# Moving the linear layer's normalisation of batches 3 to 7 from VectorE to ScalarE

## The chip, the cores and the metric

The kernel runs on one core of a Trainium2 chip, as one program. A core has a matrix engine (TensorE, PE), a vector engine (VectorE, DVE), an activation engine (ScalarE, ACT), a general one (GpSimd, POOL) and a queue engine for transfers (SyncE, SP). Each works through its own list of instructions in order; semaphores order the engines against each other. The metric is the device time of one execution in microseconds (us).

## What is computed

Four residual blocks over eight batches of 256 tokens with 256 features, float32: softmax attention, a layer with ternary weights, a linear-attention layer and a gated layer. The change lies in the third, on a layer-normalised input:

```
x = x + _L0_attn_ref(_layernorm(x, axis=-1), ...)
x = x + _L0_ffn_ref(_layernorm(x, axis=-1), ...)
x = x + _L1_attn_ref(_layernorm(x, axis=-1), L1_attn_W_in, L1_attn_b_in, L1_attn_W_out, L1_attn_b_out)
x = x + _L1_ffn_ref(_layernorm(x, axis=-1), ...)

def _layernorm(x, axis=-1, eps=1e-05):
    m = jnp.mean(x, axis=axis, keepdims=True)
    v = jnp.var(x, axis=axis, keepdims=True)
    return (x - m) / jnp.sqrt(v + eps)

# _L1_attn_ref(X, ...)
QKV = jnp.einsum('bsd,ed->bse', X, W_in) + b_in
Q, K, V = jnp.split(QKV, 3, axis=-1)
Q, K = rope(Q, D // 2), rope(K, D // 2)
A = jnp.sum(feature_map(K) * V, axis=-2)
Y = A[:, None, :] * Q
Y = jnp.einsum('bsd,ed->bse', Y, W_out) + b_out
return Y + X
```

X, the normalised input, is needed three times: for Q and K, for the weighted sum that gives A, and in the residual.

## The kernel before

The program is written engine by engine: one function for each engine holds its instructions in the order in which they run, and every dependence is a semaphore that is waited for by hand. No scheduler moves anything. x stays on the chip throughout. A batch is two tiles of 128 tokens by 256 features (`ST = 2`), so an operation "on a batch" is often a pair of instructions, one for each tile. Products are made of a high and a low part of each operand: ScalarE copies a result out of a PSUM bank as the high part, VectorE subtracts that from the bank and writes the low part, and TensorE makes three passes.

The linear layer follows the attention layer; each engine has a function `linear(n)` that is called for n = 1 to 7 and works on several batches at once. In the order of TensorE in `linear(n)`:

- `linear_k(n)` (L892): the keys of batch n. It waits for the low part of the transposed input, `linear_x_lo(n)` (VectorE, L1783).
- `linear_sum(n-1)` (L921): the token sums of the batch before, from keys that were rotated, and from the input weighed by the keys' inverse norms (`weigh`, ScalarE, L1357).
- `linear_transpose(n+1)` (L882): the transposed input of the next batch; it waits for the semaphore `linear_xn_ready` (`s_ln`), that is, for `linear_apply(n+1)`.
- `linear_out(n-2)` (L935): the output product of batch n-2, added onto a residual that ScalarE has put into the PSUM bank bY. It waits for `linear_residual(n-2)` (L1306) by `pe.wait_ge(s_lres, n + 1)`, and for `linear_y(n-2)`.
- `linear_q(n)` (L907), and for n = 2 and 3 a piece of the ternary layer of batch 7.

ScalarE's `linear(n)` (L1379) runs, in this order: `linear_residual(n-2)` (x times scale plus bias into bY, L1312), `k_squares(n)` (L1354), `linear_x_hi(n+1)` (the high part, a line of the helper `hi`, L1119), `linear_y(n-1)` (L1377, which waits for `linear_out(n-2)`, since its tile yT is single), `weigh(n)` (L1361), `linear_q(n)` (the copy of the second half of q, L1369), and then a piece of other work: the high parts of the down weights for n = 1 (L1248), the ternary layer's last batch for n = 2 (L1290, L1294), sums over the weights' low parts for n = 3 to 6 (L1268). The next function's `linear_residual` comes behind that piece.

VectorE's `linear(n)` (L1827) runs for n = 2 to 6: `linear_apply(n+1)` (L1770), `q_products(n-1)` (L1809, L1812), the ternary piece, `k_copy(n)` (L1792), `k_cosine(n)` (L1800), `linear_sum(n-1)` (L1824), `linear_x_lo(n+1)`, `linear_add(n-2)` (L1767) and odd pieces. `linear_apply` is the normalisation that the change moves:

```
                for t in range(ST):
                    u = ST * n + t
                    m = dve.tensor_scalar(xns[n % 2][:, t, :], x_tile(n, t), l_neg_mean[:, u:u + 1], l_rstd[:, u:u + 1],
                                          ALU.add, ALU.mult)
                m.then_inc(s_ln, 1)
```

It writes `xns[n % 2]`, one of two tiles named xn and xn_b, and so waits until the tile's last readers are done: the transposes (`s_lT`) and `weigh` (`s_lxs`) of batch n-2. The statistics come from GpSimd (`linear_scale`, L492): the negated mean, the reciprocal deviation `l_rstd`, and in `l_scale[:, 1]` the product of the two, which the residual uses as its bias.

Of the kernel before, what the change touches and what calls it, by code (L numbers as in the profile page):

```python
# [19 lines left out]
ACT = mybir.ActivationFunctionType  # L20
# [3 lines left out]
NB = 8  # L24
# [3 lines left out]
ST = S // P  # L28
# [18 lines left out]
def build(nc, x_in, wk_in, wv_in, wq_in, wp_in, wt_in, gb_in, bias_in, bin_in, win_in, wout_in, wgu_in, sgu_in,  # L47
          wd_in, rope_in, out):
    with ExitStack() as ctx:
        def sb(name, shape, dt=F32):  # L50
            return ctx.enter_context(nc.sbuf_tensor(name, shape, dt))

        def sem(name):
            return ctx.enter_context(nc.semaphore(name))


        x = sb("x", [P, NB * ST, D])
# [36 lines left out]
        xns = (xn, sb("xn_b", [P, ST, D]))  # L94
# [49 lines left out]
        l_rstd = sb("linear_rstd", [P, NB * ST])  # L144
        minus_one = sb("minus_one", [P, ST])
        l_scale = sb("linear_residual_scale", [P, 2, NB * ST])
# [101 lines left out]
        s_ln = sem("linear_xn_ready")  # L248
        s_lres = sem("linear_residual_in_psum")
        s_lT = sem("linear_xT_in_psum")  # L250
# [19 lines left out]
        s_lxs = sem("linear_xn_weighed")  # L270
# [8 lines left out]
        s_lrs = sem("linear_residual_scale")  # L279
# [836 lines left out]
        def _(act):  # L1116
# [153 lines left out]
            def sum_gated_lo(n):  # L1270
                src, (_, low), _ = LAYER_WEIGHTS[n]
                act.wait_ge(s_gwlo, 4 * INTS.index(n) + 4)
                sum_lo(INTS.index(n), src, low)
# [12 lines left out]
            def ternary_hi(n):  # L1286
                act.wait_ge(s_fT, n + 1)
                z = z_of(n)
                for k in range(KT):
                    m = act.activation(z[:, k * S:(k + 1) * S], ternary_bank(n)[:, k * S:(k + 1) * S], ACT.Identity,  # L1290
                                       bias=gamma_beta[:, 1, k:k + 1], scale=gamma_beta[:, 0, k:k + 1])
                m.then_inc(s_fz, 1)
                act.wait_ge(s_fz, n + 1)
                act.activation(zT[:, 0].rearrange("p k s -> p (k s)"), z, ACT.Copy).then_inc(s_fhi, 1)  # L1294

            def linear_x_hi(n, q):
                hi(xTs[q][:, 0].rearrange("p k s -> p (k s)"), bM[:, :], (s_lT, n + 1), s_lhi)

            def gated_x_hi(b, m=0, q=None):

                q = b if q is None else q
                act.wait_ge(s_gT, b + 1)
                act.activation(xT4[:, m, 0, :, q * S:(q + 1) * S], bM[:, :].rearrange("p (k s) -> p k s", k=KT),
                               ACT.Copy).then_inc(s_ghi, 1)

            def linear_residual(n):  # L1306

                act.wait_ge(s_lrs, n + 2)
                act.wait_ge(*((s_la, n) if n > 0 else (s_ya, NB)))
                for t in range(ST):  # L1310
                    at = ST * n + t
                    m = act.activation(bY[:, t * D:(t + 1) * D], x[:, at:at + 1, :].rearrange("p o d -> p (o d)"), ACT.Identity,  # L1312
                                       bias=l_scale[:, 1, at:at + 1], scale=l_scale[:, 0, at:at + 1])
                m.then_inc(s_lres, 1)
# [34 lines left out]
            def k_squares(n):  # L1349
                act.wait_ge(s_lke, n + 1)  # L1350
                if n > 0:
                    act.wait_ge(s_lkb, n)
                for t in range(ST):
                    m = act.activation(k_square[:, t, :], k_sb[n % 2][:, t, :], ACT.Square, accum_out=k_norm[:, t:t + 1])  # L1354
                m.then_inc(s_lsq, 1)

            def weigh(n):  # L1357

                act.wait_ge(s_lki, n + 1)
                for t in range(ST):  # L1360
                    m = act.activation(xw[n % 2][:, t, 0:D], xns[n % 2][:, t, :], ACT.Copy,  # L1361
                                       scale=xw[n % 2][:, t, D:D + 1])
                m.then_inc(s_lxs, 1)

            def linear_q(n):
                act.wait_ge(s_qTp, n + 1)
                if n == 0:
                    act.wait_ge(s_qbias, 1)
                act.activation(q_sb[n % 2][:, 1, :], bQ[:, S:2 * S], ACT.Identity, bias=q_bias[:, 1:2]).then_inc(s_lqe, 1)  # L1369

            def linear_y(n):
                act.wait_ge(s_lqr, n + 1)
                if n > 0:
                    act.wait_ge(s_lo, n)
                for e in range(2):
                    act.wait_ge(s_lA, 2 * n + e + 1)
                    act.activation(yT[:, e, :], q_sb[n % 2][:, e, :], ACT.Copy, scale=A_sb[:, e:e + 1]).then_inc(s_ly, 1)  # L1377

            def linear(n):  # L1379
                if n > 1:  # L1380
                    linear_residual(n - 2)
                    k_squares(n)
                linear_x_hi(n + 1, (n + 1) % 2) if n + 1 < NB else gated_x_hi(0)
                if n == NB - 1:
                    weigh(n)
                linear_y(n - 1)
                if n < NB - 1:
                    weigh(n)
                linear_q(n)
                if n == 2:  # L1390
                    ternary_hi(NB - 1)
                if n == NB - 1:
                    linear_residual(n - 1)
                    gated_x_hi(1)
                if n == 1:
                    for i in (DOWN0, DOWN1):
                        late_layer_hi(i)
                if n == 3:
                    sum_gated_lo(GU0)
                if n == 4:  # L1400
                    sum_down_lo(0)
                if n == 5:
                    sum_down_lo(1)
                if n == NB - 2:
                    sum_gated_lo(GU1)
# [88 lines left out]
        def _(dve):  # L1494
            def x_tile(b, t):
                return x[:, bass.ds(ST * b + t, 1), :].rearrange("p o d -> p (o d)")
# [273 lines left out]
            def linear_apply(n):  # L1770
                dve.wait_ge(s_lrs, n + 2)
                if n == 0:
                    dve.wait_ge(s_xTp, NB)
                if n > 1:
                    dve.wait_ge(s_lT, n - 1)
                    dve.wait_ge(s_lxs, n - 1)
# [5 lines that stand above are left out]
# [45 lines left out]
            def linear(n):  # L1827
                if n == NB - 1:
                    k_copy(n)
                    gated_apply(0)  # L1830
                    gated_moments()
                    q_products(n - 1)
                    gated_apply(1)
                    k_cosine(n)
                    linear_sum(n - 1)
                    gated_x_lo(0)
                    linear_add(n - 2)
                elif n > 1:
                    linear_apply(n + 1)
                    q_products(n - 1)  # L1840
                    if n == 2:
                        ternary_apply(NB - 1)
                    if n == 3:
                        ternary_lo(NB - 1)
                    k_copy(n)
                    k_cosine(n)
                    linear_sum(n - 1)
                    linear_x_lo(n + 1, (n + 1) % 2)
                    linear_add(n - 2)
                else:  # L1850
                    linear_x_lo(n + 1, (n + 1) % 2)
                    k_cosine(n)
                    linear_moments(NB - 2)
                    ternary_moments(NB - 1)
                if n == 2:
                    down_weights_lo(0, 3 * D, DOWN0)
                if n == 3:
                    add_bank(NB - 1, bO, s_fp, s_fb, s_fa)
                if n == 4:
                    linear_moments(NB - 1)  # L1860
                if n == 5:
                    down_weights_lo(3 * D, HT * D, DOWN1)
                if n == NB - 2:
                    ln_moments(NB, 0)
                    gated_stats()
                if n == NB - 1:
                    dve.wait_ge(s_lop, 1)
                    dve.tensor_reduce(lo_sum[:, :], bO[:, 8:12], AX.X, ALU.add).then_inc(s_lor, 1)
                    dve.wait_ge(s_lor, 1)
                    dve.tensor_scalar(lo_flag[:, :], lo_sum[:, :], 0.0, None, ALU.is_gt).then_inc(s_flag, 1)  # L1870
# [121 lines left out]
            for t in range(ST):  # L1992
                dve.wait_ge(s_x0[t], 16)
                m = dve.bn_stats(stats[:, t, :], x_tile(0, t))
            m.then_inc(s_st, 1)
            dve.wait_ge(s_st, 1)
            for t in range(ST):
                m = dve.bn_aggr(moments[:, t, :], stats[:, t, :])
# [125 lines left out]
```

## Time and profile before

| | before |
|---|---|
| median of 3 runs | 572.07 us (571.98 to 572.12) |
| the profiled execution | 571.89 us |
| its span in the trace | 570.1 us |
| PE busy | 560.8 us (98%) |
| DVE busy | 464.7 us (82%) |
| ACT busy | 370.6 us (65%) |
| POOL busy | 210.9 us (37%) |
| granted TensorE clock | 1.00 throughout |
| part of the linear layer that the change touches | about 447 to 496 us of the span |

Times in the trace count from the span's start. A line "L1312 ACT" is an instruction of line 1312 on ScalarE; a name such as bank<-x says what was written from what. Busy time of PE counts matmuls whose ends are modelled, so a wait of a few tenths between two matmul groups may hide in it; starts of groups are the safer reading.

### The profile page before, as it was taken

The page shows a single profiled execution, that of the slowest core. Times are in us where ns is not written, and L with a number is a line of the kernel's source. Part 1 is how long each engine was busy: PE and PEld are TensorE (multiplying, and loading weights), DVE is VectorE, ACT ScalarE, POOL GpSimd, SP SyncE. Part 2 cuts the span into 40 slices and gives each one's busy share as a digit, 9 for nine tenths or more (in the row PEclk, how much of TensorE's full clock was granted, in tenths as well). Part 3 has the DMA queues.
Part 4 walks back from the last instruction along what each step waited for, and adds up shares of the span by engine and source line. Part 5 has one row for each costly group of instructions (what it writes and reads, how often), then busy time and mean ns, then how long its engine had stood idle before and what let it go on. Part 6 is the DMA issues. An engine that isn't in the chain of part 4 may idle for free.

```text
span 570.1 us, 12874 instructions
## 1 busy us (share of the span) xinstructions
PE 560.8 (98%) x4138; PEld 530.7 (93%) x4138; DVE 464.7 (82%) x1475; ACT 370.6 (65%) x1037; POOL 210.9 (37%) x316
## 2 busy tenths in 40 slices
PE   9999999999999999999999999999999999999996
PEld 8899999999999999999999999999999899888885
DVE  4888789778977897798789778977877899878876
ACT  5987556566755766666657555756986677754543
POOL 3782224233223332242234223323347577413221
PEclk9999999999999999999999999999999999999999
DMA  8807000000000000000000000000000000001002
GB/s 325 303 1 231 2 1 3 1 1 0 0 0 0 0 0 0 0 0 0 0 0 0 0 0 0 0 0 1 2 1 1 1 2 1 1 1 38 6 32 77
DMA packets 9152, 14.71 MB, mean 26 GB/s; under 512 B 1568, under 2 KB 6688, under 8 KB 9120
## 3 DMA queue, kind: packets, MB, share of 16 engines
q1 hardware_dynamic: 8848, 14.04, 7.0%
q8 instruction: 18, 0.29, 0.2%
q10 hardware_dynamic: 272, 0.26, 0.1%
q14 instruction: 14, 0.11, 0.1%
HBM read 12.20 MB, written 2.10 MB: 25 GB/s over the span
## 4 chain that ended last, share of the span: by engine, by line
PE 90%; DVE 5%; ACT 3%; DMA 1%; issue 1%; POOL 0%; SPq 0%; DVEq 0%
PE bank L651 71%; PE bank L754 5%; PE bank L736 3%; PE bank L757 2%; PE bank L661 2%; PE bank L943 2%; PE bank L931 2%; PE bank L868 1%; PE bank L738 1%; DMA raw<-in_wk 1%; ACT prob L1157 1%; ACT big L1130 0%; DVE prob L1572 0%; DVE qT L1518 0%; PE bank L679 0%
## 5 line engine op out<-in xcount | busy, mean ns | idle before, releaser
L522 POOL TENSOR_SCALAR prob<-prob,rowinv 128x256 f32<-128x256 f32 (+1 forms) x127 | 96.5, 771 | 267.0 <-DVE rowinv L1588 267.0
L651 PE MATMUL bank<-xT,big 128*128 128x256 f32 x984 | 129.5, 283 | 0.1
L651 PEld LDWEIGHTS bank<-xT,big 128*128 128x128 f32 x984 | 123.2, 191 | 1.0 <-issue 0.2
L1157 ACT ACTIVATE prob<-prob,negmax 128x128 f32<-128x128 f32 (+1 forms) x256 | 112.8, 445 | 8.4 <-DVE negmax L1572 8.4
L651 PE MATMUL bank<-wp,oT 128*128 128x256 f32 x768 | 102.6, 283 | 0.0
L651 PEld LDWEIGHTS bank<-wp,oT 128*128 128x128 f32 x768 | 96.9, 190 | 0.6
L1119 ACT ACTIVATE qT<-bank 128x512 fp32r<-128x512 f32 x68 | 40.6, 597 | 71.5 <-PE bank L651 71.3
L651 PE MATMUL bank<-pT,v 128*128 128x512 f32 (+1 forms) x384 | 79.8, 343 | 0.6 <-DVE pT L1518 0.4
L651 PEld LDWEIGHTS bank<-pT,v 128*128 128x128 f32 x384 | 63.2, 189 | 9.8 <-issue 0.9
L1518 DVE TENSOR_TENSOR pT<-bank,pT 128x512 fp32r<-128x512 f32 (+1 forms) x128 | 65.2, 551 | 3.0 <-ACT pT L1119 2.9
L1119 ACT ACTIVATE pT<-bank 128x512 fp32r<-128x512 f32 (+1 forms) x128 | 55.2, 484 | 13.1 <-PE bank L754 11.0
L1518 DVE TENSOR_TENSOR qT<-bank,qT 128x512 fp32r<-128x512 f32 x68 | 46.7, 687 | 16.6 <-ACT qT L1119 16.5
L651 PE MATMUL bank<-kT,qT 128*128 128x256 f32 x384 | 59.4, 290 | 0.0
L1518 DVE TENSOR_TENSOR oT<-bank,oT 128x512 fp32r<-128x512 f32 x64 | 44.1, 688 | 15.7 <-ACT oT L1119 15.0
L651 PEld LDWEIGHTS bank<-kT,qT 128*128 128x128 f32 x384 | 49.5, 189 | 0.0
L1157 ACT ACTIVATION_READ_ACCUMULATOR prob<-prob,negmax 128x1 f32 x256 | 48.6, 190 | 0.0
L1572 DVE CUSTOM_DVE_ANT_0 prob<-bank,mask 128x256 f32<-128x256 f32 x128 | 48.6, 417 | 0.0
L651 PE MATMUL bank<-wp,big 128*128 128x512 f32 (+2 forms) x180 | 45.4, 393 | 0.1
L1119 ACT ACTIVATE oT<-bank 128x512 fp32r<-128x512 f32 x64 | 37.3, 583 | 4.3 <-PE bank L651 4.3
L736 PE MATMUL bank<-kT,qT 128*128 128x256 f32 x128 | 38.0, 348 | 0.4 <-DVE qT L1518 0.3
L754 PE MATMUL bank<-ident,prob 128*128 128x128 f32 x256 | 38.4, 272 | 0.0
L651 PEld LDWEIGHTS bank<-wp,big 128*128 128x128 f32 x180 | 32.0, 189 | 5.9 <-issue 0.3
(191 smaller groups left out, 992.4 us busy)
## 6 DMA issues: line engine op xcount, KB each, us to landing
raw<-in_wq SPq DMA_DIRECT2D x4, 512.0 KB, 6.9
raw<-in_wp SPq DMA_DIRECT2D x4, 512.0 KB, 7.3
x<-in_x SPq DMA_DIRECT2D x7, 256.0 KB, 7.0
out<-x SPq DMA_DIRECT2D x6, 256.0 KB, 2.1
raw<-in_w_gu SPq DMA_DIRECT2D x2, 640.0 KB, 5.1
raw<-in_w_in SPq DMA_DIRECT2D x1, 768.0 KB, 4.7
raw<-in_w_down SPq DMA_DIRECT2D x1, 640.0 KB, 6.9
raw<-in_wk SPq DMA_DIRECT2D x1, 512.0 KB, 4.3
```

What stands on the lines that cost most here:

```text
L522: m = pool.tensor_scalar(prob[:, j % 2, 0, a:b], prob[:, j % 2, 0, a:b], rowinv[:, j % 2, r:r + 1], None, ALU.mult)
L651: m = pe.matmul(out, lhs(a), rhs(b), start=first and i == 0, stop=last and i == len(passes) - 1, skip_group_check=True)
L661: m = pe.transpose(out[:, k * S + t * P:k * S + (t + 1) * P], src[:, t, k * P:(k + 1) * P], ident[:])
L736: pe.matmul(bS0[:, i * S:(i + 1) * S], qT[:, 0, i, 0:P], kT[:, :, g, 0:P], start=True, stop=False, skip_group_check=True)
L754: m = pe.transpose(bT0[:, i * S + r * P:i * S + (r + 1) * P], prob[:, j % 2, i, r * P:(r + 1) * P], ident[:])
L757: m = pe.transpose(bT1[:, i * P:(i + 1) * P], prob[:, j % 2, i, 2 * P:3 * P], ident[:])
L931: m = pe.matmul(bA[e][:, 0:D + 1], k_sb[n % 2][:, t, e * P:(e + 1) * P], xw[n % 2][:, t, :], start=t == 0, stop=t == ST - 1)
L943: m = pe.matmul(bY[:, t * D:(t + 1) * D], yT[:, k, t * P:(t + 1) * P], lin_out[:, k, :], start=False, stop=t + k == 2, skip_group_check=True)
L1119: act.activation(out, src, ACT.Copy).then_inc(done, 1)
L1157: m = act.activation(prob[:, j % 2, i, a:b], prob[:, j % 2, i, a:b], ACT.Exp, scale=-1.0, bias=negmax[:, 2 * i + r:2 * i + r + 1], accum_o ...
L1518: dve.tensor_tensor(out, src, f32(hi), ALU.subtract).then_inc(done, 1)
L1572: return dve.tensor_tensor_reduce(prob[:, j % 2, i, a:b], src, other, -SCALE, -MASKED, ALU.add, ALU.min, negmax[:, 2 * i + r:2 * i + r + 1])
```

## The change

VectorE's `linear_apply` for batches 3 to 7 goes. ScalarE gets a function of the same name, called behind `linear_q(n)` in its `linear(n)` for n = 1 to 5, for batch n+2: a pair of activations that compute x times `l_rstd` plus `l_scale[:, 1]`, with the same semaphores waited for and the same one raised. Batches 0 to 2 stay on VectorE.

```
+            def linear_apply(n):
+
+                act.wait_ge(s_lrs, n + 2)
+                act.wait_ge(s_lT, n - 1)
+                act.wait_ge(s_lxs, n - 1)
+                for t in range(ST):
+                    u = ST * n + t
+                    m = act.activation(xns[n % 2][:, t, :], x[:, u, :], ACT.Identity, bias=l_scale[:, 1, u:u + 1],
+                                       scale=l_rstd[:, u:u + 1])
+                m.then_inc(s_ln, 1)
+
             def linear(n):
...
                 linear_q(n)
+                if n + 2 < NB:
+                    linear_apply(n + 2)
                 if n == 2:
                     ternary_hi(NB - 1)
...
                 elif n > 1:
-                    linear_apply(n + 1)
                     q_products(n - 1)
```

On ScalarE, in `linear(1)`, this is the difference between the two orders (with a plus what is new; the rows are the weighing and the q copy of batch 1, then the high parts of the down weights):

```order
 L1361 ACTIVATE prob<-xn_b,prob 128x256 x2
 L1369 ACTIVATE qkv<-bank,q_bias 128x256
+L1386 ACTIVATE xn_b<-x,linear_residual_scale,linear_rstd 128x256 x2
 L1248 ACTIVATE big<-raw 128x1280
 L1248 ACTIVATE big<-raw 128x256
```

The pair for batch 3 stands ahead of the weight copies, and so ahead of `linear_residual(0)`, which follows them.

In `linear(3)`, where the sum over weights stands ahead of the residual of batch 2:

```order
 L1361 ACTIVATE prob<-xn_b,prob 128x256 x2
 L1369 ACTIVATE qkv<-bank,q_bias 128x256
+L1386 ACTIVATE xn_b<-x,linear_residual_scale,linear_rstd 128x256 x2
 L1268 ACTIVATE raw,lo_sums<-big 128x1408
 L1312 ACTIVATE bank<-x,linear_residual_scale 128x256 x2
```

Again the pair, now for batch 5, stands between the q copy and the residual; the places for batches 4, 6 and 7 are alike.

On VectorE, from the ternary layer's last variance in `linear(1)` to the keys of batch 2 in `linear(2)`, the order before was:

```order
L1746 TENSOR_SCALAR ternary_variance<-ternary_moments 128x2
L1779 TENSOR_SCALAR xn_b<-x,linear_negated_mean,linear_rstd 128x256 x2
L1809 SCALAR_TENSOR_TENSOR raw<-bank,q_bias,rope 128x256
L1812 SCALAR_TENSOR_TENSOR raw<-bank,q_bias,rope 64x256 x2
L1751 TENSOR_SCALAR y<-x,ternary_moments,ternary_rstd 128x256 x2
L1792 TENSOR_TENSOR qkv<-bank,b_in 128x2x256
```

Of these the row L1779 is gone, and `q_products(1)` (L1809) follows the variance at once.

## Rows read from the trace of the kernel before

**Rows 1.** Busy us by stage: stretch, length, then each engine's busy us (instructions)
```profile
447.00:455.00 8.00, 7.66 (x49) 6.80 (x48) 7.49 (x25) 5.26 (x14) 4.65 (x8) 1.00 0.00 1
475.00:482.00 7.00, 7.00 (x47) 6.50 (x46) 6.51 (x13) 5.01 (x14) 4.89 (x7) 1.00 0.01 2
```
**Rows 2.** Single instructions by line and form: ns shortest/median/longest, first and last start
```profile
L1779 DVE TENSOR_SCALAR xn_b<-x,linear_negated_mean,linear_rstd x8: 401/411/870, 430.2 to 478.8; 128x256 f32<-128x256 f32 x8
...
L1312 ACT ACTIVATE bank<-x,linear_residual_scale x16: 549/553/568, 449.6 to 499.1; 128x256 f32<-128x256 f32 x16
...
L1361 ACT ACTIVATE prob<-xn_b,prob x8: 493/497/512, 447.0 to 489.9; 128x256 f32<-128x256 f32 x8
```
**Rows 3.** Timeline around `linear(2)`: start, length, instruction [idle before <-releaser]
```profile
448.17 1.57 ACT L1248 ACTIVATE big<-raw 128x1280 fp32r<-128x1280 int32 x2
...
449.38 0.74 DVE L1779 TENSOR_SCALAR xn_b<-x,linear_negated_mean,linear_rstd 128x256 f32<-128x256 f32 x2
...
449.63 1.05 ACT L1312 ACTIVATE bank<-x,linear_residual_scale 128x256 f32<-128x256 f32 x2
...
450.03 0.48 DVE L1809 SCALAR_TENSOR_TENSOR raw<-bank,q_bias,rope 128x256 f32<-128x256 f32 x1
...
450.82 1.96 PE L943 MATMUL bank<-raw 128*128 128x256 f32 x8
...
451.54 1.25 DVE L1751 TENSOR_SCALAR y<-x,ternary_moments,ternary_rstd 128x256 f32<-128x256 f32 x2
...
452.44 1.79 PE L651 MATMUL bank<-xT,big 128*128 128x256 f32 x12
...
454.06 0.60 PE L661 MATMUL bank<-ident,y 128*128 128x128 f32 x4
...
454.84 0.69 DVE L1518 TENSOR_TENSOR qT<-bank,qT 128x512 fp32r<-128x512 f32 x1 [0.31 <-ACT qT L1119]
...
455.59 1.70 PE L651 MATMUL bank<-big,qT 128*128 128x256 f32 x12 [0.93 <-DVE qT L1518]
```
**Rows 4.** Timeline from the q copy of batch 2 to `linear_out(1)`
```profile
456.43 0.45 ACT L1369 ACTIVATE qkv<-bank,q_bias 128x256 f32<-128x256 f32 x1
...
457.02 1.68 DVE L1779 TENSOR_SCALAR xn<-x,linear_negated_mean,linear_rstd 128x256 f32<-128x256 f32 x2
...
458.36 1.04 ACT L1312 ACTIVATE bank<-x,linear_residual_scale 128x256 f32<-128x256 f32 x2
...
459.55 1.96 PE L943 MATMUL bank<-raw 128*128 128x256 f32 x8
```
**Rows 5.** Timeline from `linear_q(3)` on TensorE to `linear_out(2)`
```profile
462.30 1.58 PE L651 MATMUL bank<-qT,big 128*128 128x256 f32 x12
...
464.45 0.46 ACT L1369 ACTIVATE qkv<-bank,q_bias 128x256 f32<-128x256 f32 x1
...
466.17 1.04 ACT L1312 ACTIVATE bank<-x,linear_residual_scale 128x256 f32<-128x256 f32 x2
...
467.36 1.96 PE L943 MATMUL bank<-raw 128*128 128x256 f32 x8
```
**Rows 6.** Timeline from `linear_out(3)` to `linear_out(4)`
```profile
474.20 1.89 PE L943 MATMUL bank<-raw 128*128 128x256 f32 x8
...
476.18 0.91 ACT L1377 ACTIVATE raw<-qkv,A_sb 128x256 f32<-128x256 f32 x2 [0.65 <-issue]
...
476.99 0.89 ACT L1361 ACTIVATE prob<-xn_b,prob 128x256 f32<-128x256 f32 x2
...
478.98 1.04 ACT L1312 ACTIVATE bank<-x,linear_residual_scale 128x256 f32<-128x256 f32 x2
...
480.96 1.89 PE L943 MATMUL bank<-raw 128*128 128x256 f32 x8
```
**Rows 7.** Timeline at the last keys, `linear_k(7)` and `k_copy(7)`
```profile
484.12 1.60 PE L651 MATMUL bank<-big,qT 128*128 128x256 f32 x12
...
485.76 0.69 DVE L1792 TENSOR_TENSOR qkv<-bank,b_in 128x512 f32<-128x512 f32 x1
```

## The prediction

> **What bounds the kernel now.** I read the busy times by stage first, to see who could be the limit where the change is made; then the costs of single instructions; then the timeline of the linear layer, group by group, looking for what each TensorE group waited for. Across `linear(2)` VectorE is busy for 7.49 us of 8.00, TensorE for 7.66; three batches later TensorE is busy for all 7.00 us of 7.00, with VectorE at 6.51 and ScalarE at 5.01 [rows 1]. So early on VectorE holds TensorE back, and later TensorE sets the pace itself. The early hold shows as one wait: `linear_k(3)` starts at 455.59, after 0.93 us idle, when `linear_x_lo(3)` on VectorE (454.84, 0.69 us) is through [rows 3]. That wait is nearly all that a lighter VectorE could give back. ScalarE has the most room by its busy time, but it is in order, and the next thing behind the new pair is always `linear_residual`, for which TensorE's `linear_out` waits. So the question is how much slack that residual has, place by place.
>
> **What is removed.** Five pairs of `tensor_scalar` on VectorE. One costs about 0.41 us where nothing disturbs it [rows 2]; in `linear(2)` the pair runs from 449.38 to 450.03, when `q_products(1)` starts: 0.65 us of VectorE's chain [rows 3]. The pair for batch 4 took 1.68 us [rows 4].
>
> **What is added.** Five pairs of ScalarE activations of 128x256, SBUF to SBUF, with a scale and a bias read per partition. The trace has no such form, so I bound it. Below: the same shape with one such operand, 0.497 us each [rows 2], where a pair holds the engine for 0.81 us (476.18 to 476.99) [rows 6]. Nearest: `linear_residual`, which does the same arithmetic with both operands but into PSUM, 0.553 us each [rows 2] and 1.04 us for the pair [rows 4]. Above: 0.60 us each and no overlap, 1.2 us. I take 1.0 us for what a pair holds the engine, by the residual, whose two instructions overlap by 2 x 0.553 - 1.04 = 0.07 us. The Trainium skill (ScalarE: Activation LUTs, "What ACT_TABLE_LOAD costs") gives 186 ns plus 0.833 ns for each element plus about 93 ns for each such operand, less 93 ns of overlap: an estimated 0.98 us for the pair, by which the sum below would come to +1.0 us. No run here shows this form.
>
> **Step by step along the path.**
> - Batch 3 (`linear(1)`). The pair goes in at 448.17, ahead of the down-weight copies; the residual of batch 0 moves from 449.63 to 450.63 and ends at 451.67 (1.04 us). Add 0.15 us to TensorE, which is how `linear_out(1)` stands behind its residual (459.55 against 458.36 + 1.04) [rows 4]: `linear_out(0)` starts at 451.82 instead of 450.82 [rows 3]. From there TensorE needs 450.82 to 454.06 and 0.45 us for the four transposes, 3.7 us, to be ready for `linear_k(3)`: 455.5. VectorE meanwhile is 0.65 us early or more, `linear_x_lo(3)` starting at 454.2. So `linear_k(3)` starts at 455.5, as before within 0.1: the wait has only moved from there to `linear_out(0)`. Gain: nothing.
> - Batch 4 (`linear(2)`). The ScalarE copy of q for batch 2, at 456.43 [rows 4], hangs by `k_copy(2)` and `weigh(2)` on VectorE's chain and moves forward by 0.65 us; if `ternary_apply(7)`, 1.25 us for a pair of the same size that costs 0.74 elsewhere [rows 3], is also less disturbed, by up to 0.5 us more. I take 0.8. Then the pair, 1.0. The residual of batch 1 moves by +0.2, and nothing on TensorE stands between: `linear_out(1)` starts 0.2 late.
> - Batch 5 (`linear(3)`). The q copy starts at 464.45, but its product on TensorE was through at 462.30 + 1.58 = 463.88 [rows 5]; there VectorE's lag cost 0.54 us net of the handover, which is now gained back. With TensorE 0.2 late: 0.2 - 0.54 + 1.0 = 0.66. The residual of batch 2 ended at 467.21 and `linear_out(2)` began at 467.36, without slack [rows 5]: it is now 0.66 late.
> - Batches 6 and 7 (`linear(4)`, `linear(5)`). Here a loop closes: `linear_out(3)` frees yT, 1.98 us after its start ScalarE does `linear_y`, `weigh`, the q copy, the sum, the residual, which ends at 480.02, and 0.15 us later `linear_out(4)` could start: 5.97 us after `linear_out(3)`, where TensorE itself takes 6.76 us (474.20 to 480.96) [rows 6]. The slack is 0.79 us; the pair costs 1.0. Each of the two adds 0.2.
> - The end. `k_copy(7)` starts at 485.76, right when `linear_k(7)` ends (484.12 + 1.60) [rows 7]: what TensorE is late by then goes through to the gated layer undiminished, and what VectorE saved in batches 5 to 7 is spent waiting for it.
>
> Sum: 0.2, 0.66, 0.86, 1.06, so **+1.06 us**. With a pair of p us it is 4p - 2.92 as long as each step stays positive: p = 0.81 gives about +0.3, p = 1.1 gives +1.5; half a microsecond less or more of early VectorE in batch 4 shifts it by up to 0.35 down and 0.15 up. The profiled execution took 571.89 us; its forecast is 572.95. The median of 572.07 is 0.18 above that execution, so I forecast **573.1 us**, +0.2%, just inside what a measurement of this kernel can tell from no change (0.2%, 1.14 us). GpSimd's waits for the normalised batch 6 stay covered, as the new pair for it is done long before `linear(5)`; no transfer moves.
>
> **Rivals.**
> - *The residual loop is dearer than I price it* (slower). One mechanism: from batch 4 on, every pair lies wholly between a TensorE result and the residual that TensorE waits for. It decides from p = 1.015 us, so barely above my price; at 1.2 us it is 4 x 1.2 - 2.92 = +1.9, **574.0 us**. For it: the slack of 0.79 us is smaller than even the cheapest bound of the pair, 0.81. Against it: VectorE's early work may pay back more in batch 4. The Trainium skill (ScalarE: Activation LUTs, "Rules for kernel authors") says to leave adds and multiplies to VectorE; the trace agrees as far as prices go, 0.41 us an instruction there against 0.50 to 0.55 for ScalarE's nearest forms.
> - *VectorE's relief decides* (faster). If `linear_out(0)` is not held, because the residual of batch 0 comes in time after all, `linear_k(3)` gets back 0.65 to 0.93 us, and without the pair for batch 4, 1.68 us long [rows 4], the next batch follows: about -0.7, **571.4 us**. For it: TensorE's one visible wait is for VectorE. Against it: the ScalarE rows show no gap between 448.17 and the residual's end [rows 3], so the pair must push it. The Trainium skill (SBUF — State Buffer, "Who interferes with whom") says that a `tensor_scalar` may take a port pair shared with GpSimd and block it or be blocked; that the same pair takes 0.74 and 1.68 us here agrees, and is why I give VectorE some gain.
> - *All hides* (no change): each residual turns out to have the slack, as it does to 0.79 us in the late batches: **572.1 us**, if the pair is at its lower bound.
>
> **How the numbers follow.** My forecast's mechanism, with a price that keeps it below the bound, 0.46; the dearer loop, 0.38; relief, 0.08; all hidden, 0.08. So faster 0.08, same 0.54, slower 0.38. The forecast's own range is 572.4 to 573.6 by the bounds of p and of batch 4. The range for 8 in 10 reaches to the dearer loop and leaves out most of the relief: 571.8 to 574.1.
>
> **What would show it.** Right: activations of about 0.58 us, two of them about 1.0 us; `linear_out(0)` starting near 451.8, with `linear_k(3)` where it was; from `linear_out(2)` on TensorE idle by some tenths ahead of each, released by the residual; a period of 6.95 instead of 6.76 us for batches 6 and 7, and 6.76 again after; VectorE waiting for the q copies and for `linear_k(7)`. Wrong: `linear_k(3)` before 455.0, or `linear_out(4)` no later than 480.96 (relief), or later than 482.2 (the dearer loop). A gain elsewhere than in the linear layer would speak against all of it.

## The result, and the profile after

The changed kernel takes 572.96 us (median of 16 runs) against 571.73 us for the kernel before in the same comparison: ratio 1.0022, 95% interval 1.0015 to 1.0030, so slower by about 1.2 us. That is a difference the measurement can tell, and it lies on the very line at which the prediction called a change no change. A second comparison (the last experiment below) gave 1.0026 (1.0014 to 1.0039).

The whole-run totals move as the diff says and tell nothing of the loss: VectorE 4 us less, ScalarE 5 us more, TensorE the same. The page's first part, after (busy us, share of the span, instructions):

```profile
span 570.9 us, 12874 instructions
...
PE 560.2 (98%) x4138; PEld 529.7 (93%) x4138; DVE 460.4 (81%) x1465; ACT 375.2 (66%) x1047; POOL 209.4 (37%) x316
```

The new operation, and the residual beside it, by line and form (ns shortest/median/longest):

```profile
L1386 ACT ACTIVATE xn_b<-x,linear_residual_scale,linear_rstd x6: 587/588/593, 447.9 to 479.3; 128x256 f32<-128x256 f32 x6
L1386 ACT ACTIVATE xn<-x,linear_residual_scale,linear_rstd x4: 588/588/590, 455.7 to 472.3; 128x256 f32<-128x256 f32 x4
...
L1312 ACT ACTIVATE bank<-x,linear_residual_scale x16: 546/552/569, 450.4 to 500.0; 128x256 f32<-128x256 f32 x16
```

A new activation takes 0.588 us, against 0.41 us for what it replaces on VectorE [rows 2]. Now the places, as the timeline of the changed kernel shows them (start, length, instruction, idle time before it and what ended it). First `linear(1)` and `linear(2)`, to be read against [rows 3]:

```profile
446.85 1.70 PE L651 MATMUL bank<-big,xT 128*128 128x256 f32 x12
...
447.93 1.08 ACT L1386 ACTIVATE xn_b<-x,linear_residual_scale,linear_rstd 128x256 f32<-128x256 f32 x2
...
448.91 1.56 ACT L1248 ACTIVATE big<-raw 128x1280 fp32r<-128x1280 int32 x2
...
450.38 1.04 ACT L1312 ACTIVATE bank<-x,linear_residual_scale 128x256 f32<-128x256 f32 x2
...
451.57 1.97 PE L943 MATMUL bank<-raw 128*128 128x256 f32 x8 [0.85 <-ACT bank L1312]
451.68 0.68 DVE L1805 TENSOR_TENSOR qkv<-bank,b_in 128x512 f32<-128x512 f32 x1
...
453.82 0.69 DVE L1531 TENSOR_TENSOR qT<-bank,qT 128x512 fp32r<-128x512 f32 x1 [0.31 <-ACT qT L1119]
...
455.16 1.67 PE L651 MATMUL bank<-big,qT 128*128 128x256 f32 x12
```

The pair holds ScalarE for 0.98 us (447.93 to 448.91). Everything behind it on ScalarE is that much later, and TensorE stands still for 0.85 us ahead of `linear_out(0)`, released by the residual. The old wait of 0.93 us ahead of `linear_k(3)` is gone from its row: VectorE's low part (453.82) is now there in good time, but TensorE is not.

Then batches 4 and 5, against [rows 4, 5]:

```profile
455.39 0.46 ACT L1369 ACTIVATE qkv<-bank,q_bias 128x256 f32<-128x256 f32 x1
...
458.31 1.04 ACT L1312 ACTIVATE bank<-x,linear_residual_scale 128x256 f32<-128x256 f32 x2
...
459.49 1.97 PE L943 MATMUL bank<-raw 128*128 128x256 f32 x8 [0.48 <-ACT bank L1312]
...
463.87 0.48 ACT L1369 ACTIVATE qkv<-bank,q_bias 128x256 f32<-128x256 f32 x1 [0.33 <-PE bank L651]
...
464.38 0.48 DVE L1822 SCALAR_TENSOR_TENSOR raw<-bank,q_bias,rope 128x256 f32<-128x256 f32 x1 [1.25 <-ACT qkv L1369]
...
467.78 1.97 PE L943 MATMUL bank<-raw 128*128 128x256 f32 x8 [0.34 <-ACT bank L1312]
```

Both `linear_out` wait for the residual again. And the row of 464.38 shows what becomes of VectorE's time: it waits 1.25 us for ScalarE's q copy, which itself waits for TensorE.

Last, the late batches and the end of the linear layer, against [rows 6, 7]:

```profile
474.81 1.97 PE L943 MATMUL bank<-raw 128*128 128x256 f32 x8
...
480.65 1.04 ACT L1312 ACTIVATE bank<-x,linear_residual_scale 128x256 f32<-128x256 f32 x2
...
481.83 1.97 PE L943 MATMUL bank<-raw 128*128 128x256 f32 x8
...
486.70 0.69 DVE L1805 TENSOR_TENSOR qkv<-bank,b_in 128x512 f32<-128x512 f32 x1 [0.60 <-PE bank L651]
...
496.78 4.02 PE L651 MATMUL bank<-wp,big 128*128 128x512 f32 x16
```

From one `linear_out` to the next it is now 7.02 us (474.81 to 481.83), where it was 6.76. `k_copy(7)` waits 0.60 us for TensorE, so VectorE has time to spare at the place where the gated layer's start hangs on it.

The waits of TensorE in the stretch from 440 to 500 us sum this up (waiting line, releaser: us in total, times, longest). Before:

```profile
PE bank L651 <- DVE qT L1518: 0.9, 1, 0.9
PE bank L661 <- DVE wp L1909: 0.8, 1, 0.8
```

After:

```profile
PE bank L943 <- ACT bank L1312: 1.7, 3, 0.8
PE bank L661 <- DVE wp L1921: 0.8, 1, 0.8
```

One wait for VectorE of 0.9 us became three for ScalarE's residual of 1.7 us together. The two late ones, 0.2 to 0.3 us each by the table below, are hidden in the modelled ends of the matmuls, so these totals do not add up to the loss.

For the comparison of kernels I use starts of TensorE groups, counted from the start of `linear_k(2)`, the last group ahead of the first difference: in the trace before that is 447.09, after 446.85. The stretch from there to the first product of the gated layer (495.83 and 496.78) is 48.74 us before and 49.93 us after: **+1.19 us**, about as much as the medians differ by (1.23 us). This length is called the stretch from here on.

```profile
447.09 1.70 PE L651 MATMUL bank<-big,xT 128*128 128x256 f32 x12
...
495.83 3.99 PE L651 MATMUL bank<-wp,big 128*128 128x512 f32 x16
```

| start, counted from `linear_k(2)` | before | after | late by | predicted |
|---|---|---|---|---|
| `linear_out(0)` | 3.73 | 4.72 | +0.99 | +1.00 |
| `linear_k(3)` | 8.50 | 8.31 | -0.19 | -0.1 |
| `linear_out(1)` | 12.46 | 12.64 | +0.18 | +0.2 |
| `linear_out(2)` | 20.27 | 20.93 | +0.66 | +0.66 |
| `linear_out(3)` | 27.11 | 27.96 | +0.85 | +0.86 |
| `linear_out(4)` | 33.87 | 34.98 | +1.11 | +1.06 |
| gated layer | 48.74 | 49.93 | +1.19 | +1.06 |

### The profile page after: what moved, and what is told of

Same layout as the page of the kernel before. It is cut to its first block, busy times and chain, and to the rows that moved or that the text cites. A ratio compares the mean times of both kernels' runs of the same rounds, so it can differ in the third digit from the quotient of the medians.

```text
span 570.9 us, 12874 instructions
## 1 busy us (share of the span) xinstructions
PE 560.2 (98%) x4138; PEld 529.7 (93%) x4138; DVE 460.4 (81%) x1465; ACT 375.2 (66%) x1047; POOL 209.4 (37%) x316
## 3 DMA queue, kind: packets, MB, share of 16 engines
HBM read 12.20 MB, written 2.10 MB: 25 GB/s over the span
## 4 chain that ended last, share of the span: by engine, by line
PE 90%; ACT 5%; DVE 3%; issue 1%; DMA 1%; SPq 0%; DVEq 0%; ACTq 0%
PE bank L651 71%; PE bank L754 5%; PE bank L736 3%; PE bank L943 2%; PE bank L757 2%; PE bank L661 2%; PE bank L868 1%; PE bank L738 1%; PE bank L931 1%; DMA raw<-in_wk 1%; ACT prob L1157 1%; ACT bank L1312 1%; ACT big L1130 0%; DVE prob L1585 0%; ACT xn_b L1386 0%
```

## The experiments

Two theories that the trace alone could mix up: the loss comes from the place of the pairs ahead of the residual (the prediction's), or moving this work to ScalarE costs as such, whatever the place. All were run in five rounds beside the kernel before. The stretch is read from one trace of each run, against 48.74 before. Where an edit starts from another kernel than the one before, the text says so, and a cut shows only its main lines.

**ScalarE's cost alone.** From the changed kernel: VectorE keeps its pairs; ScalarE computes its own as well, into the room where `k_squares` leaves its squares (with a semaphore that orders the two, raised long before it is waited for).

```
+ m = act.activation(k_square[:, t, :], x[:, u, :], ACT.Identity, bias=..., scale=...)
+ m.then_inc(s_extra, 1)
  elif n > 1:
+     linear_apply(n + 1)
```

> The kernel before, with VectorE's normalisation left where it was, plus the five pairs of ScalarE activations at the places that the change gives them; their result goes to a room that nobody reads. It shows the cost on ScalarE's side alone. The theory of the prediction (the pair pushes the residual that linear_out waits for) has no relief from VectorE to set against it: linear_out(0) +1.0 us, linear_k(3) unchanged, linear_out(1) +1.0, linear_out(2) +1.4, then +0.2 for each of batches 6 and 7: +1.8 us against before. The rival that ScalarE has room to hide the pairs gives 0 to +0.3 us.

Measured: 573.65 against 571.82 us, ratio 1.0034 (1.0022 to 1.0047); stretch 50.70, **+1.96**. Its TensorE rows:

```profile
446.73 1.70 PE L652 MATMUL bank<-big,xT 128*128 128x256 f32 x12
451.45 1.96 PE L944 MATMUL bank<-raw 128*128 128x256 f32 x8 [0.85 <-ACT bank L1313]
455.23 1.69 PE L652 MATMUL bank<-big,qT 128*128 128x256 f32 x12
460.16 1.97 PE L944 MATMUL bank<-raw 128*128 128x256 f32 x8 [1.07 <-ACT bank L1313]
...
468.45 1.97 PE L944 MATMUL bank<-raw 128*128 128x256 f32 x8 [0.34 <-ACT bank L1313]
```

Counted from `linear_k(2)`, `linear_out(0)` is 0.99 late, `linear_k(3)` at its old place (8.50), `linear_out(1)` 0.97 and `linear_out(2)` 1.45 late: the places and sizes of the theory, with 0.16 us more in all than the 1.8 expected. ScalarE does not hide the pairs.

**VectorE's relief alone.** The kernel before without VectorE's five pairs.

```
  def linear_apply(n):
      ...
+     if n > 2:
+         dve.sem_inc(s_ln, 1)
+         return
```

> The kernel before with the normalisation of batches 3 to 7 left out: VectorE waits as before and raises the semaphore, but computes nothing, so the later products read what the tiles held before. It shows VectorE's relief alone. The theory: linear_k(3) starts 0.8 us earlier (the wait of 0.93 us nearly gone), linear_out(1) and (2) 0.8 to 1.0 earlier, nothing more after that, since TensorE then sets the pace: -0.8 to -1.0 us against before. The rival that VectorE bounds the whole layer would give 5 pairs, -3.7 us or more; the rival that VectorE bounds nothing gives 0.

Measured: 571.27 against 571.82 us, ratio 0.9992 (0.9983 to 1.0001), not told apart from before by its time; stretch 48.19, **-0.55**.

```profile
446.68 1.70 PE L651 MATMUL bank<-big,xT 128*128 128x256 f32 x12
...
454.71 1.70 PE L651 MATMUL bank<-big,qT 128*128 128x256 f32 x12 [0.47 <-DVE qT L1518]
...
494.87 4.02 PE L651 MATMUL bank<-wp,big 128*128 128x512 f32 x16
```

The direction is the theory's, the size is short of it: `linear_k(3)` starts 0.47 us earlier (8.03) and still waits 0.47 us for VectorE. `k_copy(2)` moved by 0.47 us here, and by 0.79 in the changed kernel (451.68 - 446.85 against 5.62 before). Of that difference 0.21 us lies ahead of `q_products(1)`, where this kernel still has the waits and the signal in VectorE's queue, and 0.11 us in `ternary_apply(7)`, which takes 1.24 us here and 1.14 us in the changed kernel. The pairs' whole 3.7 us are certainly not to be had.

**The residual first.** The changed kernel with one function call moved.

```
  def linear(n):
      if n > 1:
-         linear_residual(n - 2)
          k_squares(n)
      ...
      linear_q(n)
      if n + 2 < NB:
          linear_apply(n + 2)
+     if n < NB - 1:
+         linear_residual(n - 1)
```

> The changed kernel, with ScalarE's linear_residual(n-1) moved up: it runs right behind the new pair and ahead of the odd piece (down weights, ternary part, sums), instead of at the start of the next linear. The theory: no residual is late any more, linear_out(0) at its old place, linear_k(3) 0.8 us earlier than before; the ternary part comes 1 us later and costs some of it at linear_k(4), so -0.5 us against before and about -1.7 against the change. The rival that the pairs cost through something else than the residual (dearer ScalarE work as such, or the later transposes) leaves it at +0.8 to +1.2 against before.

Measured: 571.53 against 571.82 us, ratio 0.9995 (0.9986 to 1.0004), by its time not told apart from before, and clear of the change (1.0015 to 1.0030); stretch 48.19, **-0.55**, 1.74 us less than the change.

```profile
446.64 1.70 PE L651 MATMUL bank<-big,xT 128*128 128x256 f32 x12
450.35 1.89 PE L943 MATMUL bank<-raw 128*128 128x256 f32 x8
454.36 1.69 PE L651 MATMUL bank<-big,qT 128*128 128x256 f32 x12 [0.25 <-DVE qT L1532]
458.06 1.89 PE L943 MATMUL bank<-raw 128*128 128x256 f32 x8
462.71 1.70 PE L651 MATMUL bank<-big,xT 128*128 128x256 f32 x12
...
494.83 4.03 PE L651 MATMUL bank<-wp,big 128*128 128x512 f32 x16
```

With the same ten activations on ScalarE, no `linear_out` waits for a residual, and `linear_k(3)` starts 0.78 us earlier than before. This decides between the theories: the place costs, not the work. At `linear_k(4)` (16.07 against 16.63) part of it is lost again, as expected, since the ternary part now comes late.

**The same move in the kernel before**, as a control.

> The kernel before with the same move of linear_residual and nothing else: the control for the run with the changed kernel. The theory: linear_out(1) loses its wait of 0.25 us for the residual, linear_k(3) still waits for VectorE: -0.3 us against before. If the move itself is worth more (-0.8 or beyond), the gain of the other run is not a sign that the pair's place was the cost.

Measured: 571.89 against 571.82 us, ratio 1.0004 (0.9995 to 1.0013); stretch 48.62, -0.12. The move alone is worth next to nothing; 0.3 was too much. `linear_out(1)` does start 0.26 us earlier (12.20), but at `linear_k(4)` only 0.11 us of it is left (16.52), since the ternary part comes later.

**One batch, and two.** From the changed kernel: only the batches named are normalised on ScalarE, the others on VectorE as before. Batch 4 alone was not run.

```
- if n + 2 < NB:
+ if n + 2 in (3,):        # (5,) and (6, 7) in the other two
      linear_apply(n + 2)
```

> The changed kernel with only batch 3 normalised on ScalarE; batches 4 to 7 stay on VectorE. The theory: linear_out(0) starts 1.0 us late and uses up the wait that stood ahead of linear_k(3), which starts 0.2 us earlier; ScalarE's next residual profits from an earlier VectorE, so linear_out(1) 0.3 to 0.4 us early and that to the end: -0.4 us against before. The rival that every pair on ScalarE costs about a fifth of the change's +1.2 us gives +0.2.

Batch 3 alone: 571.39 against 571.98 us, ratio 0.9989 (0.9980 to 0.9998); stretch 48.12, **-0.62**. One pair of the five is a gain, somewhat larger than expected: `linear_out(0)` waits 0.85 us, yet `linear_k(3)` starts 0.18 us earlier than before and `linear_out(1)` 0.46, with ScalarE's residual for it 0.79 us earlier (10.48 against 11.27).

```profile
446.97 1.70 PE L651 MATMUL bank<-big,xT 128*128 128x256 f32 x12
...
451.70 1.97 PE L943 MATMUL bank<-raw 128*128 128x256 f32 x8 [0.85 <-ACT bank L1312]
...
455.29 1.67 PE L651 MATMUL bank<-big,qT 128*128 128x256 f32 x12
...
495.09 4.02 PE L651 MATMUL bank<-wp,big 128*128 128x512 f32 x16
```

> The changed kernel with only batch 5 normalised on ScalarE. The theory: nothing differs up to linear_q(3); then the residual of batch 2, which had no slack, is 1.0 us late and with it linear_out(2) and all behind: +1.0 us against before, from one pair of five. The rival of an even share gives +0.2; the rival that VectorE's relief counts gives 0 or less.

Batch 5 alone: 573.20 against 571.98 us, ratio 1.0021 (1.0012 to 1.0030); stretch 49.88, **+1.14**, at one row:

```profile
468.13 1.97 PE L943 MATMUL bank<-raw 128*128 128x256 f32 x8 [1.00 <-ACT bank L1312]
```

The pair whose residual had no slack costs its full length: `linear_out(2)` is 1.13 us late, 1.00 for the pair and 0.13 because it starts 0.49 us behind the start of the q copy (464.58 and 464.09), where the next instruction stood 0.36 us behind it before. Where these 0.13 us come from is open. By an even share it would have been 0.24 us.

> The changed kernel with only batches 6 and 7 normalised on ScalarE. The theory: the slack of the residual in the closed loop is 0.79 us and the pair costs 0.98, so 0.2 us for each of linear_out(3) and linear_out(4): +0.4 us against before. The rival of a full pair for each gives +2.0; the rival that they hide gives 0.

Batches 6 and 7 alone: 572.61 against 571.98 us, ratio 1.0014 (1.0005 to 1.0023); stretch 49.25, +0.51. `linear_out(3)` is 0.17 late, `linear_out(4)` 0.44: the pairs exceed the slack of 0.79 us by tenths, as expected, and by 0.1 us more in all than the 0.4 expected.

**Reordered.** To the residual-first kernel I added what its rows asked for: the ternary part of batch 7 off the path.

```
  # TensorE, linear(3)
- ternary(NB - 1, bO)      # ahead of linear_q(n)
  linear_q(n)
+ ternary(NB - 1, bO)
  # VectorE, linear(3)
- ternary_lo(NB - 1)       # ahead of k_copy(n)
  k_copy(n); k_cosine(n); linear_sum(n - 1)
+ ternary_lo(NB - 1)
```

> The kernel with the residual first (changed kernel, linear_residual(n-1) right behind the new pair), and the ternary part of batch 7 moved off the path as well: on TensorE behind linear_q(3) instead of ahead of it, on VectorE ternary_lo behind linear_sum(2) instead of ahead of k_copy(3). The theory: the 0.4 us that TensorE waited for the ternary part and the 0.2 us ahead of linear_k(4) go: -1.0 us against before in the linear layer. If the relief was not what the residual-first run gained, this gives nothing beyond it, -0.5 us.

Measured: 570.68 against 571.98 us, ratio 0.9983 (0.9974 to 0.9992); stretch 47.52, **-1.22**. This beats the kernel before, and the changed one by more. Its ends of the stretch, and TensorE's waits in it:

```profile
446.90 1.69 PE L651 MATMUL bank<-big,xT 128*128 128x256 f32 x12
...
494.42 4.02 PE L651 MATMUL bank<-wp,big 128*128 128x512 f32 x16
```

```profile
PE bank L661 <- DVE wp L1922: 0.8, 1, 0.8
PE bank L651 <- DVE qT L1532: 0.3, 1, 0.3
```

**And the wait at the second gated transpose.** VectorE's `gated_x_lo(0)` moved ahead of `k_cosine(7)` and `linear_sum(6)`, on top of the reordered kernel.

> The reordered kernel, and in VectorE's linear(7) gated_x_lo(0) ahead of k_cosine(7) and linear_sum(6) instead of behind them. It is aimed at the one wait of TensorE that the change leaves as it was, 0.8 us ahead of the second gated transpose. Expected: that wait goes, k_cosine(7) comes 0.7 us later and holds linear_sum(7) a little, so 0.4 us beyond the reordered kernel, -1.6 us against before. If the rotated keys of batch 7 are what TensorE waits for next, it is 0.

Measured: 570.68 against 571.96 us, ratio 0.9978 (0.9969 to 0.9987); stretch 47.35, -1.39, so by the traces 0.17 us beyond the reordered kernel and not the 0.4 expected; by their times the two are not told apart. The wait of 0.8 us is gone, and a new one took half of its place: TensorE's token sums now wait for GpSimd's rotated keys, which hang on the later `k_cosine(7)`.

```profile
PE bank L931 <- POOL qkv L483: 0.4, 1, 0.4
PE bank L651 <- DVE qT L1532: 0.3, 1, 0.3
```

**The reordered kernel without the moved work**, as a control: normalisation back on VectorE.

> The reordered kernel with the normalisation of batches 3 to 7 back on VectorE: the control that tells what the moved work is worth once no residual waits for it. The theory: the wait of 0.9 us ahead of linear_k(3) is back, and the order costs or gains little besides: -0.1 to -0.3 us against before, so the move to ScalarE is worth about 1 us in this order. If it gives -1.0 like the reordered kernel, the order alone made the gain and the moved work none.

Measured: 571.91 against 571.96 us, ratio 1.0004 (0.9995 to 1.0013); stretch 48.63, -0.11. The wait for VectorE ahead of `linear_k(3)` is back:

```profile
455.72 1.71 PE L651 MATMUL bank<-big,qT 128*128 128x256 f32 x12 [1.03 <-DVE qT L1519]
```

Neither the order nor the move gains alone; together they give 1.1 us over this control.

**The change again**, beside the last two.

> The changed kernel once more, beside the two above on one chip. Expected: +1.2 us against before, as measured for the change, and its linear layer 1.2 us longer in the trace.

Measured: 573.57 against 571.96 us, ratio 1.0026 (1.0014 to 1.0039); stretch 49.92, +1.18.

## Why the prediction was right, and where it was off

- *The size.* Forecast 573.1, measured 572.96; as a difference +1.06 forecast and +1.23 measured. That the times agree to 0.14 us is partly luck: the forecast started from 572.07 us, 0.34 above the 571.73 of the comparison, and its difference was 0.17 too small. It lies at the boundary between the two cases that held most of the chance, so the split of 0.54 to 0.38 was about all that could be said.
- *The price of a pair.* I took 1.0 us between bounds of 0.81 and 1.2; it is 0.98, two activations of 0.588 us that overlap. The estimate by the Trainium skill (ScalarE: Activation LUTs, "What ACT_TABLE_LOAD costs") was 0.98 us as well: trace and page agree to the hundredth, also in the single instruction (0.585 us worked out, 0.588 measured).
- *Batch 3.* Right: the pair moved the wait from `linear_k(3)` to `linear_out(0)`. `linear_k(3)` came 0.19 us earlier instead of 0.1, as its transposes took 0.36 us (454.80 to 455.16) and not 0.45. That the pair yields nothing holds for the change; batch 3 alone does gain 0.62 us, because the earlier VectorE then speeds up the next residual and no other pair spends that.
- *Batch 4.* The 0.8 us by which ScalarE's q copy comes forward were a guess between 0.65 and 1.15: measured 0.80 (455.39 against 456.43, each from its `linear_k(2)`). The trace gives 0.68 us for the missing pair, up to the start of `q_products(1)`, and 0.11 us for `ternary_apply(7)`, 1.14 us instead of 1.25. The half microsecond that the prediction varies there can only be the width of that range, from 0.65 to 1.15.
- *Batch 5.* Right to the hundredth, +0.66, and the run with batch 5 alone shows that this one residual had no slack.
- *Batches 6 and 7.* The closed loop with a slack of 0.79 us was right; the period is 7.02 us, not 6.95.
- *The end.* The lateness goes through, as said, with 0.08 us more between `linear_out(4)` and the gated layer than I had.
- *What the sum lacked.* With the measured price of 0.98 us its formula, 4p - 2.92, gives 1.00 us (at 1.0 us it gives 1.08; the 1.06 is rounded on the way). The measured 1.19 is 0.04 more at batch 5, 0.07 more at batch 7 and 0.08 more at the end. The last two have a term that the prediction left out: a `linear_out` that had to wait takes 1.61 to 1.62 us up to the next TensorE group, where one that did not takes 1.54 to 1.55; so it is in the traces of all runs, where nothing else holds the next group up. Here are the group behind `linear_out(4)` before (started at 480.96 [rows 6]) and, after, ScalarE's `linear_y` behind `linear_out(3)` (474.81) and the group behind `linear_out(4)` (481.83):

```profile
482.51 1.78 PE L651 MATMUL bank<-xT,big 128*128 128x256 f32 x12
```

```profile
476.86 0.91 ACT L1377 ACTIVATE raw<-qkv,A_sb 128x256 f32<-128x256 f32 x2 [0.88 <-issue]
...
483.45 1.78 PE L651 MATMUL bank<-xT,big 128*128 128x256 f32 x12
```

  So yT comes free 2.05 us after the start of `linear_out(3)` instead of 1.98, and the loop takes 5.97 + 0.98 + 0.07 = 7.02 us. What the 0.07 us are made of is not shown. My price, 0.02 us too high for each of four pairs, hid part of this: that the total came so near is partly luck.
- *VectorE's savings.* They are waited away, as said; where I had 0.8 to 1.0 us for the relief alone, the run showed 0.55. Of what `linear_k(3)` lacks there, 0.21 us lies where that kernel still waits and signals; that these instructions take the time is not shown, and how much a relief without them would give is open.
- *The rivals.* The dearer loop did not come to pass: its price was 0.98, below the 1.015 from which I let it decide, yet the measured 1.23 us lies above the 1.14 us that belong to this bound, by the small terms above. Relief and "all hides" are excluded by the waits in the changed kernel and by the run with the extra pairs.

## What to carry to other kernels

Before moving work to an engine with a low busy share, look at what stands behind the new place in its queue and who waits for that: here a pair of 0.98 us cost between -0.6 us (batch 3 alone) and +1.1 us (batch 5 alone), by the slack of the one instruction behind it and by what VectorE's relief gave back. If that slack is smaller than the work, move the waited-for instruction ahead of the new work in the same edit; here the move alone lost 1.2 us, the reordering alone changed nothing that the times show, and together they gained 1.2 us. An engine that falls behind only at one place needs relief only there: what VectorE saved in the later batches turned into waiting.

## What was not expected

The same arithmetic on ScalarE, 128x256 with scale and bias per partition, takes 0.588 us when it writes SBUF and 0.552 us when it writes PSUM, 36 ns apart. And a wait that looked like VectorE's alone, 0.8 us ahead of the second gated transpose, gave back only 0.17 us when VectorE was reordered, since GpSimd's rotation stood right behind it.
